# Causal attention with a gated feed-forward layer: the second chunk of tokens is transposed by DMA, and the fallback branch is taken once

### Which function is being tuned?

```python
# x (1, 2048, 256); 16 heads of queries, 4 groups of keys and values, head size 16; all float32
xn = _layernorm(x)
q, k, v = xn @ Wq + bq, xn @ Wk + bk, xn @ Wv + bv          # split into heads; k, v repeated 4 times
q_r = rope(q / (norm(q) + 1e-6) * alpha * sqrt(16))
k_r = rope(k / (norm(k) + 1e-6))
scores = einsum('bhtd,bhsd->bhts', q_r, k_r) / sqrt(16)      # causal
y = (softmax(scores) @ v) @ Wo + bo
gate, up = split(x @ ternary(w_gate_up).T)                  # hidden size 1024
h = silu(gate) * up
out = x + y + rms_norm(h) @ ternary(w_proj).T                # the feed-forward layer sees xn
```

### What does the change do?

Chunk 1's five T units and their copies are gone. Its `qs` is turned by DMA, in four transfers, one for each block, with queries and keys together (24 head slots of 64 rows); chunk 2 likewise now has four such transfers where it had eight; chunk 3 keeps eight. `stacks` is laid out so that queries and keys of one chunk lie side by side. On VectorE the rotation of chunk 1 (`rope_b(1)`) moves from the start of chunk 0's attention to behind the copy of the first pass's sum. The projections of blocks 12 to 15 move from chunk 1's steps 11, 13, 15, 17 to chunk 2's steps 1, 3, 5, 9. The branch on `big` is taken once on each of TensorE (ahead of the first transposes of `xn`) and VectorE (ahead of the plan), each side with its own copy of all that follows of the plan, instead of once for each chunk.

```diff
-TDMA = 2 * BPC * 16
+TDMA = BPC * 16
...
-Q_STEP = {11: 12, 13: 13, 15: 14, 17: 15}
+Q_STEP = {1: 12, 3: 13, 5: 14, 9: 15}
...
-TURN_IN_0 = {11: 2}
...
-        if c == 1 and n - first[c] in Q_STEP:
+        if c == 2 and n - first[c] in Q_STEP:
             plan.append(("Q", Q_STEP[n - first[c]]))
-        for _ in range(TURN_IN_0.get(n, 0)):
-            plan.append(("T", 1, left_1.pop(0)))
         if n == last0:
 
-            plan += [("V", n - 1), ("V", n)] + [("T", 1, k) for k in left_1]
+            plan += [("V", n - 1), ("V", n), ("N", 0)]
...
-        qst = stacks[:, 0:HEADS * CH].rearrange("p (b h t) -> p b h t", b=2, h=HEADS // 2)
-        kst = stacks[:, HEADS * CH:HEADS * CH + GROUPS * T].rearrange("p (g t) -> p g t", g=GROUPS)
...
+        QW, KW = HEADS // 2 * CH, GROUPS * CH
+        QCOL = [0, QW + KW, 0, QW + KW]
+        KCOL = [2 * (QW + KW), 2 * QW + KW, QW, 2 * (QW + KW) + KW]
+
+        def qst(c):
+            return stacks[:, QCOL[c]:QCOL[c] + QW].rearrange("p (h t) -> p h t", t=CH)
...
+        def kst(c):
+            return stacks[:, KCOL[c]:KCOL[c] + KW].rearrange("p (g t) -> p g t", t=CH)
...
+        def both(c):
+            return stacks[:, QCOL[c]:QCOL[c] + QW + KW].rearrange("p (h t) -> p h t", t=CH)
...
-        BY_ACT = [("T", c, UNITS[j]) for c in (0, 1) for j in (1, 3)]
+        BY_ACT = [("T", 0, UNITS[j]) for j in (1, 3)]
...
-                    if i == 1 and 0 < c < NCH - 1:
-
-
-                        for k in range(2):
-                            sp.wait_ge(stack_ready, 2 * (c + 1) + 2 - k)
-                            for n in range(BPC):
-                                cols = slice(CH * (c + 1) + BLK * n, CH * (c + 1) + BLK * (n + 1))
-                                if k == 0:
-                                    sp.dma_start_transpose(kst[:, :, cols], qs_rows[:, n, HEADS * ROWS:KSLOT * ROWS]).then_inc(turned_in, 16)
-                                else:
-                                    sp.dma_start_transpose(qst[:, (c + 1) % 2, :, BLK * n:BLK * (n + 1)],
-                                                           qs_rows[:, n, 0:HEADS * ROWS]).then_inc(turned_in, 16)
+                    if i == 1 and c < NCH - 1:
+
+                        sp.wait_ge(stack_ready, 2 * (c + 1) + 2)
+                        for n in range(BPC):
+                            cols = slice(BLK * n, BLK * (n + 1))
+                            if c + 1 < NCH - 1:
+                                sp.dma_start_transpose(both(c + 1)[:, :, cols], qs_rows[:, n, :]).then_inc(turned_in, 16)
+                            else:
+                                sp.dma_start_transpose(kst(c + 1)[:, :, cols], qs_rows[:, n, HEADS * ROWS:KSLOT * ROWS]).then_inc(turned_in, 16)
+                                sp.dma_start_transpose(qst(c + 1)[:, :, cols], qs_rows[:, n, 0:HEADS * ROWS]).then_inc(turned_in, 16)
...
-                if kind == "c" and c == 1 and i == RATIO - 1:
+                if kind == "c" and c == 2 and i == 0:
...
-                    dve.wait_ge(turned, NT * min(c, 2))
-                    if c == NCH - 1:
-                        dve.wait_ge(turned_in, TDMA)
+                    dve.wait_ge(turned, NT)
+                    if c > 1:
+                        dve.wait_ge(turned_in, TDMA * (c - 1))
...
+            def attend(large):
+
+                for e in plan:
+                    if e[0] == "T":
+                        _, c, k = e
+                        if e not in BY_ACT:
+                            dve.wait_ge(turned, NT * c + UNITS.index(k) + 1)
+                            turn_out(nc.vector.tensor_copy, c, k, pairh(SLOT[e])).then_inc(turned_out, 1)
+                    elif e[0] == "R":
+                        c = e[1]
+                        if large:
+                            row_maxima(c)
...
+                    elif e[0] == "S":
+                        if e[1] == 0:
+                            squares(1)
+                            rope_a(1)
...
+                    elif e[0] == "N":
+                        normalise(e[1], 0)
+                        if e[1] == 0:
                             normalise(0, 1)
                             squares(2)
                             rope_a(2)
                             rope_b(2)
...
-                    with nc.vector.If(big > 0):
-                        row_maxima(c)
...
+                            nc.vector.tensor_copy(yraw[:, i % 2, :], acc(i)).then_inc(acc_out, 1)
+                            if c in (0, 2) and i == 0:
+                                rope_b(c + 1)
...
+            linked = count[0]
+            with nc.vector.If(big > 0):
+                attend(True)
+            done, count[0] = count[0], linked
+            with nc.vector.Else():
+                attend(False)
+            assert count[0] == done
...
+            def project_and_attend(large):
+
+                x_turn(0, pp[:, 0, :])
+                pe.wait_ge(wqkv_in, 48)
...
+                        pe.wait_ge(turned_out, sum(e not in BY_ACT for e in plan if e[0] == "T" and e[1] <= c))
+                        if c == 0:
+                            pe.wait_ge(turned_out_act, 2)
                         else:
+                            pe.wait_ge(turned_in, TDMA * (c if c < NCH - 1 else c + 1))
+                        if large:
...
+            with nc.tensor.If(big > 0):
+                project_and_attend(True)
+            with nc.tensor.Else():
+                project_and_attend(False)
```

More of the change, by code:

```diff
@@ L61, in attention_plan @@
     last0 = 3 * RATIO - 1
-    left_1 = list(UNITS)
     first = {}
@@ L325, in turn_out @@
             if k == 0:
-                return copy(kst[:, :, CH * c:CH * (c + 1)].rearrange("p g (n t) -> p n g t", n=BPC),
+                return copy(kst(c)[:, :, :].rearrange("p g (n t) -> p n g t", n=BPC),
                             src.rearrange("p (n g t) -> p n g t", n=BPC, g=GROUPS))
             tb = k - 1
-            return copy(qst[:, c % 2, :, BLK * tb:BLK * (tb + 1)],
+            return copy(qst(c)[:, :, BLK * tb:BLK * (tb + 1)],
                         src[:, 0:HEADS // 2 * BLK].rearrange("p (h t) -> p h t", h=HEADS // 2))
@@ L883, in _ @@
             big = nc.vector.value_load(bigf[0:1, 0:1], min_val=0, max_val=1)
[L884 to L893, removed]
+            def attend(large):
[13 more added lines that the diff above has]
+                            rope_a(1)
+                    elif e[0] == "O":
+                        _, c, half = e
+                        dve.wait_ge(xbo_ready, c + 1)
+                        dve.wait_ge(o_psum, 2 * c + half + 1)
+                        b0 = BPC * c + 2 * half
+                        rows = x[:, b0:b0 + 2, :]
+                        nc.vector.tensor_tensor(rows, pair(SLOT[e])[:, 0, :].rearrange("p (n c) -> p n c", c=C), rows,
+                                                ALU.add).then_inc(o_out, 1)
+                        if half:
+                            if c == 1:
+                                squares(c + 2)
+                                rope_a(c + 2)
+                            pieces(c + 1, 0)
+                    elif e[0] == "N":
+                        normalise(e[1], 0)
+                        if e[1] == 0:
                             normalise(0, 1)
@@ L897, in _ @@
                             rope_b(2)
-                elif e[0] == "R":
-                    c = e[1]
-                    with nc.vector.If(big > 0):
-                        row_maxima(c)
[L902 to L954, removed]
@@ new lines, in attend @@
+                    elif e[0] == "M":
+                        scale_h(pair(SLOT[e])[:, 0, 0:128])
+                    elif e[0] == "W":
+                        u = e[1]
+                        dve.wait_ge(w_turned, u + 1)
+                        src = pair16(SLOT[e])
+                        if u == 0:
+                            ins = nc.vector.tensor_copy(wguT[:, :, 0:F], src.rearrange("p (a h) -> p a h", a=2))
+                        elif u == 1:
+                            ins = nc.vector.tensor_scalar(wguT[:, :, F:2 * F], src.rearrange("p (a h) -> p a h", a=2),
+                                                          hscale[:, 0:1], None, ALU.mult)
+                        else:
+                            ins = nc.vector.tensor_copy(wpT[:, :, :], src.rearrange("p (h c) -> p h c", c=C))
+                        ins.then_inc(w_turned_out, 1)
+                    elif e[0] == "V":
+                        n = e[1]
+                        c, i, kind = steps[n]
+                        if n == LASTV[(c, i)]:
+                            dve.wait_ge(values_done, n + 1)
+                            p = RATIO * c + i
+                            if p >= 2:
+                                dve.wait_ge(y_in[i % 2], 32 * (p // 2))
+                            nc.vector.tensor_copy(yraw[:, i % 2, :], acc(i)).then_inc(acc_out, 1)
+                            if c in (0, 2) and i == 0:
```

(191 more changed lines are left out.)

### What did one profiled run look like?

One profiled execution on the slowest core, in us unless ns is written; L12 is line 12 of the kernel. 1 busy time (PEld: TensorE's weight loads), 2 busy tenths in 40 slices (PEclk: granted clock), 3 DMA queues, 4 the chain that ended last, 5 costly groups with the idle time before them and its releaser, 6 DMA issues.

```text
span 430.1 us, 7386 instructions
## 1 busy us (share of the span) xinstructions
PE 381.2 (89%) x2820; PEld 149.6 (35%) x2820; DVE 274.1 (64%) x574; ACT 332.7 (77%) x422; POOL 138.7 (32%) x195
## 2 busy tenths in 40 slices
PE   4778869799997999898979989999999899999994
PEld 4445314124321142212112221211223466565663
DVE  4869895998430419998104499996422766666665
ACT  1277866796797979999979999999998556666660
POOL 5640375065045040303020040200202354646452
PEclk9889988699998999999999999999999999999999
DMA  6600002000380000116300002120000000101011
GB/s 165 172 0 2 3 22 72 11 0 2 71 150 4 27 0 2 50 50 114 84 27 2 27 24 75 49 75 2 24 2 2 24 2 0 51 0 52 0 51 49
DMA packets 28364, 16.53 MB, mean 38 GB/s; under 512 B 18848, under 2 KB 25760, under 8 KB 28320
## 3 DMA queue, kind: packets, MB, share of 16 engines
q1 hardware_dynamic: 27744, 15.73, 14.0%
q10 hardware_dynamic: 576, 0.21, 0.2%
HBM read 6.50 MB, written 2.10 MB: 20 GB/s over the span
## 4 chain that ended last, share of the span: by engine, by line
PE 35%; ACT 28%; DVE 18%; issue 13%; POOL 2%; DMA 1%; POOLq 0%; DVEq 0%; ACTq 0%
ACT probs L602 27%; PE pp L1200 12%; PE pp L1153 7%; PE pp L1216 5%; PE pp L1132 4%; PE pp L1086 3%; DVE yden L807 2%; PE pp L1005 2%; POOL probs L500 2%; DVE rb L350 1%; DVE ra L355 1%; DVE ra L360 1%; DMA x<-in_L_attn_x_dram 1%; DVE ra L717 1%; DVE nvb L642 1%
## 5 line engine op out<-in xcount | busy, mean ns | idle before, releaser
L602 ACT ACTIVATE probs<-pp 128x1024 f32<-128x1024 f32 x272 | 252.3, 1134 | 24.1 <-PE pp L1132 23.8
L1153 PE MATMUL pp<-probs,vst 128*32 128x512 f32 (+3 forms) x1280 | 150.9, 555 | 8.9 <-POOL probs L500 5.9
L500 POOL TENSOR_SCALAR_AFFINE_SELECT probs<-probs 128x256 f32<-128x256 f32 (+1 forms) x112 | 55.0, 509 | 231.2 <-ACT probs L602 228.7
L1132 PE MATMUL pp<-stacks 64*128 64x512 f16 (+3 forms) x640 | 99.1, 359 | 19.8 <-issue 5.4
L1132 PEld LDWEIGHTS pp<-stacks 64*128 64x128 f16 x640 | 24.8, 94 | 143.5 <-ACT probs L602 114.8
L528 POOL TENSOR_TENSOR probs<-probs 128x512 f32<-128x512 f32 x28 | 42.7, 1525 | 35.7 <-ACT probs L623 35.6
L1200 PE MATMUL pp<-xh,qkv 128*128 128x512 f16 x128 | 48.5, 379 | 1.4 <-DVE probs L973 1.4
L1200 PE MATMUL pp<-xl,qkv 128*128 128x512 f16 x128 | 48.5, 379 | 0.0
L1153 PEld LDWEIGHTS pp<-probs,vst 128*32 128x32 f32 x1280 | 27.5, 110 | 58.1 <-issue 41.8
L944 DVE COPY yraw<-pp 128x512 f32<-128x512 f32 x16 | 10.9, 689 | 57.0 <-PE pp L1153 57.0
L614 ACT ACTIVATE probs<-pp 128x512 f32<-128x512 f32 x32 | 19.1, 597 | 30.7 <-PE pp L1200 30.5
(11 more groups left out here) (142 smaller groups left out, 361.1 us busy)
## 6 DMA issues: line engine op xcount, KB each, us to landing
x<-in_L_attn_x_dram SPq DMA_DIRECT2D x4, 512.0 KB, 5.5
w<-in_L_ffn_w_gate_up_dram SPq DMA_DIRECT2D x8, 256.0 KB, 2.7
ynum<-yraw SPq DMA_DIRECT2D x16, 128.0 KB, 2.7
yden<-yraw SPq DMA_DIRECT2D x16, 128.0 KB, 3.0
out_dram<-x SPq DMA_DIRECT2D x3, 512.0 KB, 3.2
w<-in_L_ffn_w_proj_dram SPq DMA_DIRECT2D x4, 256.0 KB, 2.7
out_dram<-x SPq DMA_DIRECT2D x4, 128.0 KB, 1.8
wqkv<-in_L_attn_Wq_dram SPq DMA_DIRECT2D x1, 256.0 KB, 6.2
```

What stands on the lines that cost most here:

```text
L500: nc.gpsimd.affine_select(out=d, in_=d, compare_op=ALU.is_ge, fill=0.0, base=0, pattern=[[0, d.shape[1]], [1, BLK]], channel_multiplier=-1 ...
L602: nc.scalar.activation(probs_v[:, n % PRING, 2 * p:2 * p + 2, :], pair(SLOT[("S", n, p)])[:, :, :], ACT.Exp, scale=exp_scale).then_inc(pro ...
L1132: ins = mm(pair(SLOT[u])[:, j, col:col + CH - q0], kst[rows, i, BLK * s:BLK * (s + 1)], qst[rows, c % 2, RATIO // 2 * i + p, q0:CH], start ...
L1153: ins = mm(acc(i)[32 * r:32 * r + 32, q0:CH], vst[:, s, i, :], probs_v[:, n % PRING, bank, col:col + CH - q0], start=s == 0, stop=n == LAS ...
```

### What were the times without the change?

| what | us |
|---|---|
| median of 3 runs (lowest to highest) | 432.65 (430.44 to 433.29) |
| the profiled execution | 431.88 |
| its span in the trace | 430.1 |
| busy: TensorE matmul, ScalarE, VectorE, GpSimd | 381.2, 332.7, 274.1, 138.7 |
| chain that ended last: TensorE, ScalarE, VectorE, issue | 35%, 28%, 18%, 13% |

### What happened to the run time?

The kernel now needs 2.0% more time.

| | before | changed |
|---|---|---|
| median of 4 runs, us | 432.97 (430.44 to 433.53) | 439.95 (439.33 to 441.54) |
| ratio to before, 95% interval | | 1.0199 (1.0152 to 1.0245) |
| span of the profiled execution | 430.1 | 438.0 |

The kernel became 2.0% slower. The forecast was no change, 432.2 us. Stages and rows are those of the one profiled execution of each kernel.

What follows compares the result with a forecast made beforehand. The prediction took ScalarE's exponentials and their pauses to set the attention's time: 432.65 us, plus 4 at the border of chunks 0 and 1, minus 4 at the next two, minus 0.5 at chunk 0, about 432.2, between 427.5 and 437.

Steps and rivals of the forecast that it cites:

- The step that failed: Chunks 1 and 2: the four late projections cost TensorE the same in chunk 2 as in chunk 1; no term in the sum.
- The jump: VectorE, ahead of the plan: its one far jump gives back the some 0.5 us gained at chunk 0.
- The border of chunks 0 and 1: Before chunk 1: four wide DMAs take 12 to 13 us, chunk 1 starts near 80.5 instead of 76.8, about 4 us lost.
- The forecast's warning for a slower time: Chunk 1's start: wide transfers take as long as the eight or longer, TensorE returns at lower clock; 438 us; over 1% slower 0.20.
- The branches: Borders of chunks 1 and 2, 2 and 3: ScalarE's idle 2.0 and 2.3 us nearly all goes, about 4 us gained.
- The sum: Whole kernel: 432.65 + 4 - 4 - 0.5 = about 432.2 us; within 1% of before 0.56.

### Why was the prediction wrong?

**The main cause of the slowdown is the move of the four late projections out of chunk 1: their work was added to chunk 2, and chunk 1 did not get shorter for it, because TensorE now stood still there, waiting for VectorE.** Put alone into the kernel before, the move made it 1.0195 times as slow (1.0138 to 1.0253), against 1.0199 for the whole change. With the projections put back the changed kernel took 431.36 us, 1.0043 times the kernel before (1.0004 to 1.0081).

**The step that failed.** The forecast said in one sentence that the four projections cost TensorE the same in chunk 2 as in chunk 1, and so put 0 into the sum. Their work does cost about the same: chunk 2 grew by 3.4 us (4.1 us against the changed kernel with the projections back), and a chunk 1 that hardly stops is some 4 us shorter without them, 53.3 us against 56.9 and 57.7 with them. What the forecast left out is what they did where they stood. Chunk 0's output projection, at chunk 1's step 12, takes one of three PSUM slots, and the slot comes free when VectorE has added it to `x`; VectorE reaches that addition only after it has rotated chunk 2. Before, the projections delayed TensorE and then filled it, so that it waited 0.22 us. Without them it stood still for 5.37 us (5.72 with the move alone, 5.81 with chunk 1 turned by TensorE again). Counted from the start of chunk 1, TensorE came to that wait after 25.9 us, and after 28.6 with the projections back; VectorE's addition ended after 31.2 us, and after 28.8. So about half of the wait is that TensorE came sooner, and the rest that VectorE came later. TensorE went on at a granted clock of 0.50, the 1.2 GHz level, for about 6 us, its values in 1.93 instead of 1.07 us, and ScalarE idled 4.89, 1.44 and 2.60 us. Chunk 1 took 59.8 us. With chunk 0's output projections two steps later in chunk 1, and every other part of the change in place, chunk 1 took 53.3 us and the kernel 432.70. That run took away the long wait and the low clock together, so what each of the two costs is not separated.

**What helped VectorE to be late.** Without the projections GpSimd's subtraction for `xl` came sooner, at 109.89 us, into the rotation of chunk 2, and the four instructions it met took 4.04 us; with it behind the rotation they took 1.78 us with the projections back and 2.20 before. The same was seen at other places where a GpSimd instruction with two inputs fell on VectorE's (2.40 us for a copy of 0.36 to 0.49, and 6.33 us for four products of 1.90 that met two of them). No run took GpSimd's instruction away alone, so the 2 us that it adds to the 5.4 are read from the traces and not isolated. The Trainium skill, "SBUF — State Buffer", section "SBUF: two separate sides", says that a VectorE instruction with two SBUF inputs and a GpSimd instruction that reads SBUF share a pair of ports under an exclusive lock, where the later one blocks for the whole instruction. The trace agrees: the 1.8 to 2.3 us added are near the length of the GpSimd instruction, 2.35.

**The jump.** The forecast gained 0.5 us from the branch removed at chunk 0 and said that VectorE's one far jump gives it back, but its sum still took the 0.5 off. VectorE idled 3.67 us behind the jump, and 0.57 without it, so the jump cost about 3 us where 0.5 was allowed for it. It sat on the path to chunk 0's first exponential. With VectorE branching at every chunk again, in place of the jump, chunk 0 began 2.9 us sooner but chunk 1 only 0.3 us sooner, because GpSimd's addition of the output bias then fell on the split's last copy. That is one execution, of 440.12 us; the median of that kernel was 437.53 us, with an interval that reaches the changed kernel's.

**The border of chunks 0 and 1.** Right in kind, though its sizes were off: the attention waited there for the split of chunk 1's rows and then for the DMAs, which cost more than TensorE's turns. The forecast estimated 12 to 13 us for four wide DMAs. It took 14.7 us for the eight of before, having added the time to landing to the end of the last issue; it counts from that issue's start, and the eight took 13.4. The four took 9.9, from their first issue at 72.93 to TensorE's start at 82.79. The forecast put chunk 1's start at 80.5 us; it was 83.5, since the split ended at 72.9 and not 66.8. Of these 6.1 us, 4.8 are the later start of chunk 0: some 3 by the jump, the rest with a lower clock in this execution (0.66 between 40 and 50 us), which four kernels with the same code up to there did not have (1.00); they began chunk 0 at 48.9 to 50.6 us. The other 1.3 us lie in VectorE's work between chunk 0's start and the split's end, 21.7 us in place of 20.5. So chunk 0, though 4.5 us shorter, ended at 71.1 us and not sooner than before (70.8). Turned by TensorE instead, with all else of the change, the wait before chunk 1 was 7.05 us in place of 12.39. The forecast's warning for a slower time, 438 us, was that TensorE would come back from this wait at its lower clock and hold chunk 1's first steps: the clock was 0.50 from 82 to 90 us, but the first six exponentials took 5.61 us, as before (5.60). That the measured time lies near the warning's is chance.

**The branches.** Right: the waits of 2.0 and 2.3 us at the next two borders went to 0, 4.3 us gained where 4 were forecast.

**The sum.** With the projections back the stages differ from before by +3.8 (chunk 0's start), -4.5 (chunk 0), +6.4 (border), -0.8 (chunk 1), -2.0, -0.7 (chunk 2) and -2.3 us, which is 0 in the profiled executions and 1.9 us (0.2 to 3.5) by the ratio. The forecast of the other parts, about -0.5 us in all, was thus near, and partly by luck: chunk 1 began 5.7 us later there and not 3.7, and chunks 1 and 2 gave back 1.5 us that the forecast did not have. The term it had set to zero decided.

### What carries over to other kernels?

Work moved out of a stage also takes away the time that it filled: before it is priced at zero, look which wait on another engine ends just behind it (here 0.22 us, on VectorE's addition), because that wait is the slack that the stage has. When an engine gets faster or emptier, consumers of a small ring of slots reach their slowest release sooner; move the work that waits for that release, or whose slot is released late, along with the rest (here chunk 0's output projections, two steps later, made chunk 1 6.5 us shorter). And a gain ahead of a transfer can vanish when it makes a VectorE and a GpSimd instruction fall together (a copy of 0.49 us took 2.40): check what the neighbour runs at the new time.

### What did the runs show of the hardware?

- Behind a jump on VectorE over a whole unused copy of its plan the engine idled 3.44 to 3.67 us in five kernels, with no wait in the profile, against 0.57 in the three kernels without it: the jump cost about 3 us. The Trainium skill, "Advanced Engine Details and Errata", section "Control Flow Timing", states about 108 ns for a compare-and-branch; here the measurement decides, and it is over twenty-five times that. Whether the time is that of fetching code was not tried.
- A transposing DMA of 24 slots was issued in 1.8 us and landed after 4.2, against 1.3 and 3.4 for one of 16 slots before; four of them moved in 9.9 us what the eight (four of 16 and four of 8) took 13.4 us for. The landing of the wide ones:

```profile
DMA to landing us min/median/max: 4.0/4.2/4.4
```

- Four small transfers on another engine's queue stretched the issue of the four wide ones from 7.1 to 11.1 us.
- The first exponential came between 46.4 and 51.2 us. The kernel with only the projections moved has the code of before up to there and began at 48.67 instead of 46.35, with a mean granted clock of 0.83 against 1.00 between 40 and 50 us:

```profile
40.00:50.00 10.00, 7.05 (x65) 5.43 (x65) 7.06 (x14) 3.83 (x5) 0.17 (x1) 0.83 0.01 2
```

So of that row of the stage table some 1 to 2 us are the execution's and not the kernel's.
